# Six stages of a two-layer macaron network in one instruction block instead of seven

**Profiler page.** How to read it: one execution, slowest core, us unless ns; L and a number is a source line. 1 busy time by engine, 2 the same in 40 slices (tenths; PEclk the granted TensorE clock), 3 DMA queues, 4 the chain that set the end, 5 groups by cost and what they waited for, 6 DMA issues and landing times. The chain is left out here.

```text
span 906.1 us, 14871 instructions
## 1 busy us (share of the span) xinstructions
PE 828.0 (91%) x3879; PEld 623.9 (69%) x3879; DVE 702.2 (78%) x2278; ACT 500.8 (55%) x871; POOL 148.5 (16%) x256
## 2 busy tenths in 40 slices
PE   4789999999996977999999998899999768899998
PEld 4777777777774765777777775677776338677776
DVE  4877888899886774898888899677775976677773
ACT  1218878877772765777878864233333455233333
POOL 3710222221001121210222200010100524010100
PEclk9899999999997997999999999899999989999999
DMA  8102222321120402211222230000000000000001
GB/s 264 31 18 78 94 95 93 93 86 44 62 89 3 90 8 94 76 58 57 93 93 93 93 94 0 1 1 0 0 0 1 0 1 1 1 13 23 12 12 35
DMA packets 29918, 45.32 MB, mean 50 GB/s; under 512 B 2801, under 2 KB 11569, under 8 KB 29618
## 3 DMA queue, kind: packets, MB, share of 16 engines
q1 hardware_dynamic: 29874, 44.81, 16.0%
HBM read 42.30 MB, written 2.42 MB: 49 GB/s over the span
## 5 line engine op out<-in xcount | busy, mean ns | idle before, releaser
L963 ACT ACTIVATE room<-bank,cols 128x512 f32<-128x512 f32 x256 | 171.5, 687 | 75.2 <-PE bank L874 74.0
L1284 ACT ACTIVATE hid_hi<-bank 128x512 fp32r<-128x512 f32 x128 | 75.3, 599 | 115.4 <-PE bank L1227 115.4
L1312 DVE SCALAR_TENSOR_TENSOR hid_lo<-bank,hid_hi 128x512 fp32r<-128x512 f32 x128 | 86.8, 688 | 61.6 <-ACT hid_hi L1284 61.6
L874 PE MATMUL bank<-xt_hi,ew_hi 128*128 128x512 f32 x256 | 128.3, 501 | 1.7 <-PEq L1391 1.1
L1035 DVE SCALAR_TENSOR_TENSOR room<-bank,cols,room 128x512 f32<-128x512 f32 x128 | 95.6, 747 | 43.6 <-PE bank L888 34.1
L895 PE MATMUL bank<-room,ew 128*128 128x512 f32 x256 | 120.3, 592 | 0.0
L508 POOL TENSOR_SCALAR powed<-moments 128x4 f32<-128x4 f32 x48 | 9.6, 201 | 640.9 <-DVE moments L496 640.9
L874 PE MATMUL bank<-xt_lo,ew_hi 128*128 128x512 f32 x256 | 102.7, 401 | 0.0
L874 PE MATMUL bank<-xt_hi,ew_lo 128*128 128x512 f32 x256 | 101.2, 395 | 0.0
L1068 DVE TENSOR_TENSOR hid_lo<-room,hid_hi 128x1024 fp32r<-128x1024 f32 x64 | 78.0, 1218 | 9.5 <-ACT hid_hi L970 9.5
L1046 DVE TENSOR_TENSOR room<-room 128x512 f32<-128x512 f32 x112 | 76.5, 683 | 0.2
(11 more groups left out here) (242 smaller groups left out, 1698.3 us busy)
## 6 DMA issues: line engine op xcount, KB each, us to landing
room<-w_rows_dram SPq DMA_DIRECT2D x128, 256.0 KB, 5.2
room<-global_dram SPq DMA_DIRECT2D x4, 512.0 KB, 9.2
out<-x SPq DMA_DIRECT2D x8, 256.0 KB, 2.3
room<-in_ew SPq DMA_DIRECT2D x1, 1024.0 KB
ew<-in_ew SPq DMA_DIRECT2D x1, 1024.0 KB, 4.7
room<-in_w SPq DMA_DIRECT2D x2, 512.0 KB
mats<-in_mats SPq DMA_DIRECT2D x1, 596.0 KB, 5.0
rows<-in_rows SPq DMA_DIRECT2D x1, 340.5 KB, 3.4
```

The source lines that it names most:

```text
L874: last = nc.tensor.matmul(chip.bank[H[u % 4]][:], w[:, u, :], v[:, p, :], start=k == 0, stop=k == 2)
L963: nc.scalar.activation(hid[:, u % 8, :], chip.bank[H[u % 4]][:], ACT.Gelu, bias=chip.cols[:, COL["eb1"]][:, u:u + 1]).then_inc(gelu_done, 1)
L1284: nc.scalar.activation(chip.hid_hi[:, u, :], chip.bank[H[u % 4]][:], ACT.Relu).then_inc(hi_done, 1)
L1312: nc.vector.scalar_tensor_tensor(out=chip.hid_lo[:, u, :], in0=chip.bank[H[u % 4]][:], scalar=0.0, in1=chip.hid_hi[:, u, :].bitcast(F32), ...
```

**Starting point.**

| What | Before |
| --- | --- |
| median time | 907.71 us |
| the profiled execution's own time | 907.8 us |
| its span | 906.1 us |
| TensorE matmul busy | 828.0 us (91%) |
| VectorE busy | 702.2 us (78%) |
| ScalarE busy | 500.8 us (55%) |
| GpSimd busy | 148.5 us (16%) |
| mean granted clock | 0.974 |

**Reference program.**

```python
STAGES = ("ffn0", "attn0", "ffn0", "ffn1", "attn1", "ffn1")
# ffn0: 8 experts of width 256, the two best weighted by a softmax, then a rotation and a gate
h = gelu(xn @ ew1[e] + eb1[e]); eo = h @ ew2[e] + eb2[e]; moe = sum_e(eo * w[e])
for i in range(3):
    moe = moe @ expm(gens[i])              # 128x128, antisymmetric generators
gate = sigmoid(concat(abel, moe) @ gc_w + gc_b)
mixed = abel * (1 - gate) + moe * gate
# attn0: softmax attention inside segments of 32 tokens, plus one among the segments' first tokens
# ffn1: the best of 32 experts of width 32, relu(relu(x @ w1 + b1) @ w2 + b2)
# attn1: q, k, v through batch norm and a sigmoid, then (q * k) @ (v^T v) per head
```

**Modification.** All stages now return their instruction streams, and one block runs them one behind another on each engine. Every stage has late parts, which the next stage calls at chosen slots of its own chunk 0. In ffn0 the routing of chunk 0 moves to the stage's own first slots too. The exponentials are kept as exp - 1 = E and doubled by E <- 2E + E*E, 20 times, with a fixed shrink of 2^-20 and a polynomial of degree 6. The norm is not measured any more. The first 512 tokens and one half of ew1 are loaded early; w1, w2 and b1 are loaded and split inside the first ffn0. In attn0 the chain of the segments' first tokens starts one chunk later, the joined value and output weights are made in the setup, and five of the eight global additions move into the second ffn0. White space is left out of the diff.

```diff
-DEGREE = 11
-SQUARINGS = 18
+DEGREE = 6
+SQUARINGS = 20
...
+    shrink = 2.0 ** -SQUARINGS
...
+        rows = args["x"].rearrange("(t p) d -> p t d", p=P)
+        sp.dma_start(x[:, 0:TPC, :], rows[:, 0:TPC, :]).then_inc(loaded_x0, 16)
...
-            pool.wait_ge(norm_step, 2)
-            nc.gpsimd.partition_all_reduce(norm, col_max, P, RMAX).then_inc(all_norm, 1)
...
+            dve.wait_ge(taylor_mm, NROT * (DEGREE - 2) + i + 1)
+            nc.vector.tensor_scalar(power[:, i].rearrange(pair), exp_bank[i], shrink, None, ALU.mult).then_inc(
+                square_kept, 1)
+        dve.wait_ge(loaded_x0, 16)
+        front.moments_step(dve, 0, 0)
             for j in range(SQUARINGS):
                 for i in range(NROT):
                     dve.wait_ge(squared, NROT * j + i + 1)
-                    nc.vector.copy_predicated(power[:, i].rearrange(pair)[:, 0:n], across(over_bits[:, j:j + 1], [P, n]),
-                                              exp_bank[i][:, 0:n]).then_inc(square_kept, 1)
+                e = power[:, i].rearrange(pair)
+                nc.vector.scalar_tensor_tensor(out=e, in0=e, scalar=2.0, in1=exp_bank[i], op0=ALU.mult,
+                                               op1=ALU.add).then_inc(square_kept, 1)
...
-                if j == 6:
-                    front.normed_step(dve, 0, 0)
...
+        front.normed_by_scalar(act, 0, 0)          # setup, ScalarE
+        front.keep_and_high_by_scalar(act, 0, 0)
...
 def ffn0_stage(chip, front, ahead, before):
+        front.logits_step(pe, 0, 0)                # TensorE
+        before.late_tensor(pe, -1)
             chunks(pe, body)
-            rot_step(NCH - 1, 1)
+    def late_tensor(pe, slot):
+        if slot == 0:
+            rot_step(pe, NCH - 1, 1)
...
+        front.route_first(dve, 0, 0)               # VectorE
+        before.late_vector(dve, 0)
+        front.route_second(dve, 0, 0)
             chunks(dve, body)
-            gate_dots(NCH - 1, 1, 1)
-            difference(NCH - 1, 1)
-            mix(NCH - 1)
+    def late_vector(dve, slot):
+        if slot == 0:
+            gate_dots(dve, NCH - 1, 1, 1)
+            difference(dve, NCH - 1, 1)
+        if slot == 1:
+            mix(dve, NCH - 1)
...
 def attn0_stage(chip, front, ahead, before):
-    ADDED = ((), (), (), (), (), (0,), (1, 2), (3, 4))
+    ADDED = ((), (), (), (), (), (), (0,), (1, 2))
+    ADDED_LATE = {1: 4, 2: 3, 5: 5, 6: 6, 7: 7}
...
+        with nc.Block() as block:
+            @block.tensor
+            def _(pe):
+                for stage in stages:
+                    stage.tensor(pe)
+                stages[-1].late_tensor(pe, 0)
```

More of the change, by code:

```diff
@@ L13 @@
 from contextlib import ExitStack
+from dataclasses import dataclass
+from typing import Callable
 import concourse.bass as bass
@@ L71 @@
 AT1 = dict(
-    back=5, turn=6, logits=9, one_turn=12,
-    y=0, one_kept=5,
-    add=5, moments=0, normed=1, keep=2, split=2, route=4)
+    back=5, turn=6, logits=9, one_turn=12, late=2,
+    y=0, one_kept=5, late_gate=2,
+    add=5, moments=0, normed=1, keep=2, split=2, route=4, late_add=(2, 3))
 def layout(*fields):
@@ L164, in buf, with rooms @@
         return self.sb(name, shape, dt)
[L166 to L168 removed]
+    def rooms(self, *fields, at=0):
+        out = []
         for shape in fields:
@@ L181, in rooms, with nothing @@
         return out
+def nothing(eng, slot=0):
+    pass
+@dataclass
+class Stage:
+    sync: Callable
+    tensor: Callable
+    scalar: Callable
+    vector: Callable
+    gpsimd: Callable
+    late_sync: Callable = nothing
+    late_tensor: Callable = nothing
+    late_scalar: Callable = nothing
+    late_vector: Callable = nothing
+    late_gpsimd: Callable = nothing
 def wait(eng, sem, value):
@@ L252, in setup @@
[L252 to L269, removed]
@@ new lines, in late_vector @@
+            nc.vector.tensor_copy(chip.rotation[:], rot_bank).then_inc(rot_kept, 1)
+        if slot == 13:
+            dve.wait_ge(ffn1_weights, 1)
+            dve.wait_ge(small_high, 4)
+            dve.wait_ge(sel_step, 7)
+            rows = chip.block_expert[b1_rows]
+            nc.vector.scalar_tensor_tensor(out=rows, in0=rows.bitcast(F32), scalar=chip.low_row[b1_rows, 0:1],
+                                           in1=raw_b1[b1_rows], op0=ALU.mult, op1=ALU.add).then_inc(ffn1_bias, 1)
@@ new lines, in late_tensor @@
+    def late_tensor(pe, slot):
+        if slot == -1:
+            pe.wait_ge(square_kept, NROT * (SQUARINGS + 1))
+        if slot == 0:
+            pe.wait_ge(plus_one, 3)
+            nc.tensor.matmul(rot_bank, power[:, 1, 0, :], power[:, 0, 1, :], start=True, stop=True).then_inc(rot_mm, 1)
+        if slot == 2:
+            pe.wait_ge(rot_kept, 1)
+            nc.tensor.matmul(rot_bank, power[:, 0, 0, :], power[:, 2, 0, :], start=True, stop=True).then_inc(rot_mm, 1)
+        if slot == 6:
+            pe.wait_ge(rot_kept, 2)
@@ L813, in coming, with ffn0_stage @@
     return front, c + 1, 1 - p
-def ffn0_stage(chip, front, ahead):
+def ffn0_stage(chip, front, ahead, before):
     nc, x = chip.nc, chip.x
@@ L1173, in _ @@
-        @block.gpsimd
-        def _(pool):
-            def body(c, p):
-                f, n, q = coming(front, ahead, c, p)
-                if f:
-                    wait_alone(pool, kept_done, TPC * (base + c), chip.sem("pool_passed"))
-                    f.power_step(pool, n, q)
-            chunks(pool, body)
-def ffn1_stage(chip, front, ahead, out):
+                    last = nc.tensor.matmul(chip.bank[OUT[e % 2]][:], chip.ew2[:, u, :], hid[:, u % 8, :],
+                                            start=j == 0, stop=j == HC - 1)
@@ new lines, in out_product, with first_abel, logits_and_abel @@
+            last.then_inc(out_done, 1)
+        def first_abel():
+            for t in range(TPC):
+                last = nc.tensor.matmul(chip.bank[ABEL][:, t * P:(t + 1) * P], chip.xt[:, 0, t * P:(t + 1) * P],
+                                        chip.mats[:, MAT["abel"]], start=True, stop=True)
+            last.then_inc(abel_mm, 1)
+        def logits_and_abel(c, p):
+            if known(c) == 1:
+                pe.wait_ge(abel_biased, 2 * base + 2)
+            else:
+                pe.wait_ge(tail_step, TAIL * (base + c - 2) + DOTS + 1)
+            front.logits_and_abel_step(pe, c, p)
@@ new lines, in between @@
+        def between(slot, c, p):
+            if known(c) == 0:
+                before.late_tensor(pe, slot)
+                if slot == AT0["first_abel_mm"]:
+                    first_abel()
+                if slot == AT0["first_w_turn"]:
+                    front.rows_turn_step(pe, 0, 0)
+            if slot == AT0["rot"] and known(c) != 0:
+                rot_step(pe, c - 1, 1 - p)
+            f, n, q = coming(front, ahead, c, p)
+            if f:
+                if slot == AT0["turn"]:
+                    f.turn_step(pe, n, q)
+                if slot == AT0["logits"]:
+                    if f is front:
+                        logits_and_abel(n, q)
+                    else:
+                        f.logits_step(pe, n, q)
+                if slot == AT0["w_turn"]:
+                    if f is front:
+                        pe.wait_ge(abel_biased, 2 * (base + n) + 2)
+                    f.rows_turn_step(pe, n, q)
@@ new lines, in body @@
+        def body(c, p):
+            for e in range(E0):
+                hidden(c, p, e)
+                between(2 * e, c, p)
+                if e >= LAG:
+                    out_product(c, e - LAG)
+                elif known(c) != 0:
+                    out_product(c - 1, e - LAG + E0)
+                between(2 * e + 1, c, p)
+        front.logits_step(pe, 0, 0)
+        before.late_tensor(pe, -1)
+        chunks(pe, body)
+        for e in range(E0 - LAG, E0):
+            out_product(NCH - 1, e)
@@ new lines, in late_vector, with on_gpsimd, body @@
+    def late_vector(dve, slot):
+        if slot == 0:
+            gate_dots(dve, NCH - 1, 1, 1)
+            difference(dve, NCH - 1, 1)
+        if slot == 1:
+            mix(dve, NCH - 1)
+    def on_gpsimd(pool):
+        def body(c, p):
+            f, n, q = coming(front, ahead, c, p)
+            if f:
+                wait_alone(pool, kept_done, TPC * (base + c), chip.sem("pool_passed"))
+                f.power_step(pool, n, q)
+            if known(c) == 0:
+                before.late_gpsimd(pool)
+        chunks(pool, body)
@@ L1188, in ffn1_stage @@
+    return Stage(on_sync, on_tensor, on_scalar, on_vector, on_gpsimd, late_tensor=late_tensor, late_scalar=late_scalar,
+                 late_vector=late_vector)
+def ffn1_stage(chip, front, ahead, before, out):
     nc, x = chip.nc, chip.x
@@ L1358, in attn0_stage, with on_sync, back_step @@
-def attn0_stage(chip, front, ahead):
+    def on_sync(sp):
+        if ahead:
+            return
+        for c in range(NCH):
+            sp.wait_ge(x_new, base + c + 1)
```

(224 more changed lines are left out.)

1887 lines of the change are left out of this document (838 added, 1049 removed).

**Estimate beforehand.** TensorE bounds the four long feed-forward stages, which the change leaves alone; setup (-23 us), stage joints and clock sum to -49 us, less 8 given back, leaving -41: 867 us, between 855 and 879.

**After the run.** Change in run time: -4.0%.

The kernel takes 870.79 us (median of 4 runs, 870.42 to 871.08) against 907.46 us before: a ratio of 0.9595, with a 95% interval of 0.9578 to 0.9611. The profiled execution took 870.42 us, with a span of 868.7 us.

What follows compares the result with a forecast made beforehand.

Steps and rivals of the forecast that it cites:

- doublings that start earlier: Setup: without the norm and with five Taylor rounds, the doublings start near 9.5 us instead of about 24.0, 14.5 earlier.
- two more rounds: Setup: twenty doubling rounds in place of eighteen cost 2.6 us more.
- the normalisation's move to ScalarE: Setup: the first chunk's front leaves VectorE for ScalarE, saving the 4.93 us in which three small normalisations crawled.
- the routing and the rotation behind the first expert matmul: Setup: routing and rotation move behind the first expert matmul, which saves about 6 us.
- 7 us behind each ffn0: Joints ahead of attn0 and ffn1, where TensorE is busy 2.13 of 8.50 and 7.22 of 14.60 us: 7 us from each.
- 6 at the end of attn0: End of attn0: 5.38 us of waiting for the routing, and the turn behind it, give 6 us.
- the two joints of attn1: Joints of attn1: the two give 2 us together.
- the clock: After the pauses at the joints TensorE restarts at a lower granted clock; that is worth some 4 us in all.
- The 8 us that the forecast took off as given back: Late expert weights in both ffn0, global additions and late parts on VectorE, and small-weight splits cost 8 us together.
- the reason named first: Both ffn0: the first expert weights come later than they are wanted; part of the 8 us given back.
- the small weights are split on engines in use: Last item of the 8 us given back: splitting the small weights loads engines in use; no size of its own.
- The way to a slower kernel that the forecast named: Late parts block in-order engines, routed weights 10 us late in both ffn0, doubling step 0.9 us: 915 us; slower, chance 0.03.

**Why the prediction was right, and where its sum was not.**

The forecast was 867 us, between 855 and 879; 870.79 us was measured.

The main cause of the gain is the setup, where the chain of the exponentials was shortened and the first chunk's normalisation was taken off VectorE: the first expert matmul moved from 63.9 to 41.2 us, 22.7 of the 37.4 us between the spans, where 23 had been forecast. The sum was right, but its terms hold only together. The forecast took 14.5 us for doublings that start earlier, less 2.6 for two more rounds, and 4.93 for the normalisation's move to ScalarE, 16.8 in all.

Put alone into the kernel before, the new exponentials let the doublings start 14.0 us earlier, but moved the first expert matmul by 2.7 us, and the kernel took 909.25 us against 907.02. Started earlier, the doublings ran into the normalisation, an in-order step of VectorE that waited 5.84 us for GpSimd and then took 7.21 us beside GpSimd's splitting of the weights. With GpSimd's power step, which makes the normalisation's scale, put ahead of a weight split as well, the matmul stood at 57.7 us and the four normalisations took 9.78 us; with the normalisation on ScalarE besides, at 47.1 us, which is 16.8 us sooner than before. (That last kernel's median is 896.31 us; the trace is of its fastest execution, 891.82.) The forecast thus had as a small term of its own what the rest hung on. Its 4.93 us were read from three of the four normalisations, which took 5.59 us in the old schedule; in the new one their move is worth 10.6. Without it the earlier start brought 6.2 us at the first expert matmul, and nothing in the kernel's time.

The last 5.9 us, to 41.2, are what the forecast put at 6 for the routing and the rotation behind the first expert matmul. No run took them alone, and the earlier load of the first tokens and the block's end that is gone are in them; the traces put 2.7 of them between the last doubling and the first expert matmul, 2.9 us apart there and 0.2 in the kernel after.

The joints between stages: the forecast was 7 us behind each ffn0, 6 at the end of attn0, 2 for the two joints of attn1, and 4 for the clock. With the late parts of the stages put back to the end of their stages the kernel took 882.63 us, 11.8 us more, and with a block for each stage as well 888.99 us, 6.4 us more. So hiding the tails and dropping the five block ends are worth 18.2 us together, net of what the late parts cost in the next stage's first chunk. The routing of the second ffn0 stayed behind its first expert matmuls in both kernels, so its share of the 6 us is not in that. Outside the setup the forecast had 18 us net, and 14.7 came. The clock rose as forecast, from 0.89 to 0.99 in attn0, but what that is worth was not measured by itself. An estimate from the trace: TensorE's busy time there fell from 52.7 to 49.5 us, of which 1.25 us are matmuls that moved to the setup, so about 2 us, half of the 4.

The 8 us that the forecast took off as given back were too few, and the reason named first was not the largest. The expert weights that come later than they are wanted held VectorE for 1.92 us in the first ffn0 and 1.98 in the second. The first chunk of the first ffn0 alone lost 6.6 us, and that of the second 2.6 (its rotation came 39.1 us behind its first expert matmul and comes 41.7 us behind it now). The forecast had "the small weights are split on engines in use" as its last item there. With GpSimd's splits cut the first chunk won 1.3 us back; with w1 loaded before the stage in place of behind its first broadcasts it won 3.4, and the kernel took 866.52 us. The wait for a load, in order ahead of the gelus, was in no term.

The 2 us for the joints of attn1 did not come: from the first ffn1's first matmul to the end of the span the kernel after takes 336.3 us against 335.5. In its trace TensorE waits 1.18, 0.77, 0.97 and 0.87 us in the first chunk of the first ffn1, for VectorE, which has the tail of ffn0 to do there; before, it waited 0.75 us there once. No run tried that.

The way to a slower kernel that the forecast named did not come about: one doubling round of the new kind takes 1.3 us, as the old one did (seven of the new take 9.21 us), and the late expert weights held VectorE for under 2 us in each ffn0, not 10.

VectorE's slow instructions stand beside GpSimd's splits in every trace: 9.78 us for four `tensor_scalar` normalisations that took 1.11 us with no split on GpSimd beside them, and 2.61 and 3.21 us for two `tensor_tensor` instructions that took 0.68 and 1.23 with GpSimd's splits cut. The Trainium skill, in SBUF — State Buffer, section Who interferes with whom, says that a VectorE `tensor_scalar` in a two-port mode and GpSimd block each other fully on a port pair that they share, and that a VectorE instruction with two SBUF inputs contends with a GpSimd instruction that reads SBUF. The traces agree in the lengths; in which mode the `tensor_scalar` ran no trace shows. The doubling steps, which have one input in PSUM, passed beside the same splits: 21 of them took 9.21 us, 0.44 us each, while GpSimd split ew1 from 16.4 to 21.1 us.

**What to carry to other kernels.**

A chain that two engines pass to and fro can be shortened and gain nothing, if another step stands in order on one of them and waits for a third engine: after shortening it, ask what each in-order step now meets, and price a collision by where it will stand and not by where it stood. Tails of stages are worth hiding under the next stage's first matmuls even with the barriers gone: here 11.8 us for five tails against 6.4 for the five block ends. When a load is made lazy, look at what is queued ahead of it and at which in-order engine waits for it: moving one 512 KB load forward was worth 4.3 us here.

**What the runs showed of the hardware.**

With the exponentials alone changed, VectorE paused twice at the start of each of two loop passes in the first ffn0, without waiting for any engine, for 8.1 us in all, and TensorE stopped behind it. VectorE's timeline has the first two of the four pauses:

```profile
141.61 0.29 DVE L480 BATCH_NORM_STATS2 stats<-x 128x6 f32 x1 [2.09 <-issue]
144.09 0.68 DVE L480 BATCH_NORM_STATS2 stats<-x 128x6 f32 x3 [2.18 <-issue]
```

The traces show what VectorE stood for. The jump back to the loop's start is at 137.7 us; the sequencer goes on at 141.4 and stops once more from 141.6 to 144.1. Packets of 8 KB on the queue that loads instructions start at 138.5, 139.0 and 142.0 us, and again at 194.1, 194.5 and 197.6 around the second pair of pauses; the kernel before moves none on it between 135.9 and 284.6. In all the queue moved 35 packets there, and 25 in the kernels before and after. First the whole execution, then 137.7 to 144.2 us of it:

```profile
q14 instruction: 35, 0.29, 0.1%
...
q14 instruction: 3, 0.02, 2.3%
```

TensorE waited 4.4 us for it, behind both pairs, and the first ffn0 was 4.8 us longer. The second kernel with these exponentials, GpSimd's power step first, has the same 35 packets and four pauses of 7.5 us in all.

The Trainium skill, in Runtime: NRT & Kernel Launch, section Instruction fetch mechanics, says that a taken branch to code outside the engine's two resident pages makes it fetch the page before it goes on. The trace agrees: the packets lie in the pauses, about 2 us a time.

Why only these two kernels pause is less sure. Up to the loop's first jump back VectorE has done 320 instructions in them (its sequencer's not counted), 337 in the kernel before and 317 in the kernel after, and a pass of the loop has 152. With 21 memsets that bring the number back to 337 (and the normalisation gone from VectorE) the queue is back at 25 packets, the pauses are gone, and the first ffn0 is 4.8 us shorter. That speaks for the place of the loop's code; but the two changes of that run were not parted, and the kernel after differs from those that pause by three instructions only.
